# A pause between pairs of scatters in the expert tiles, in place of waits for h products

### Which function is being tuned?

```python
x = x + attention(layernorm(x))          # 32 batches, 256 rows, 8 heads
# experts, u = layernorm(x) as 8192 rows of 128
gates = sigmoid(u @ centroids.T)
topk_vals, topk_idx = top_k(gates, 2)
gates = mask / sum(mask)
h = gelu(u @ W1[e] + b1[e])              # 128 -> 512
outs = h @ W2[e] + b2[e]                 # 512 -> 128
x = x + einsum('ne,end->nd', gates, outs)
```

### Which lines change?

In every later tile (4 to 38) the waits for h products go, and POOL runs an addition of 128 x 256 fp32 values into the unused tile `rest` after the scatters 1 and 3, as the early tiles do with a memset. Ahead of each addition stands a wait for the pause before it; in the loop its value is worked out from the tile's number. The early tiles keep their memset.

```diff
+            steady = [0]
+
+            def pause_at(count):
+
+                wait(pool, paused, count)
+                pads = pad_rows[:, 0:2, 0:D]
+                pool.tensor_tensor(rest[:, 0:2 * D].rearrange("p (c d) -> p c d", d=D), pads, pads, ALU.add).then_inc(paused, 1)
...
                     for c in range(SLOTS // P):
-                        if not t.early and c > 0 and not (t.fixed and n + 3 >= FFN_TILES):
-                            products = 4 * (n + 3) + c if t.fixed else pool.to_reg(4 * (n + 3) + c)
-                            pool.wait_ge(const_ready, 3)
-                            pool.wait_ge(h_psum, products)
                         pool.indirect_dma_start(
                             comb_rows, bass.IndirectOffsetOnAxis(gate_row[r][:, c, 1:2].bitcast(I32), 0),
                             res[r][:, c * P:(c + 1) * P], None, bounds_check=last_row,
                             oob_is_err=False).then_inc(added[r], 16)
-                        if t.early and c % 2 == 1:
-                            pause()
+                        if c % 2 == 1:
+                            if t.early:
+                                pause()
+                                steady[0] = pauses[0] - 2 * (n + 1) if c == 3 else None
+                            else:
+                                pause_at(2 * n + steady[0] + c // 2)
```

### What did one profiled run look like?

How to read it: one execution, slowest core, us unless ns; L and a number is a source line. 1 busy time by engine, 2 the same in 40 slices (tenths; PEclk the granted TensorE clock), 3 DMA queues, 4 the chain that set the end, 5 groups by cost and what they waited for, 6 DMA issues and landing times.

```text
span 695.9 us, 14685 instructions
## 1 busy us (share of the span) xinstructions
PE 585.2 (84%) x3993; PEld 450.5 (65%) x3993; DVE 535.3 (77%) x1588; ACT 469.4 (67%) x872; POOL 426.4 (61%) x485
## 2 busy tenths in 40 slices
PE   8799989999999989998766979669999999999200
PEld 7576666666666666666545767558788888888100
DVE  6778899999999999989656687445777777777274
ACT  3356777777777777766659867457888888888000
POOL 5313436777787777768685688764566666666600
PEclk9979999999999999999989999898999999999755
DMA  5636535645545654544165568787887787786099
GB/s 132 174 92 176 144 119 166 174 147 162 151 139 152 175 168 130 151 133 124 63 199 175 168 202 222 207 222 211 239 258 223 235 244 238 233 239 199 12 402 322
DMA packets 107570, 127.33 MB, mean 183 GB/s; under 512 B 19949, under 2 KB 86009, under 8 KB 106496
## 3 DMA queue, kind: packets, MB, share of 16 engines
q1 hardware_dynamic: 89600, 105.34, 51.9%
q0 software_dynamic: 9088, 16.94, 7.4%
q10 hardware_dynamic: 8832, 4.46, 2.2%
HBM read 69.26 MB, written 33.72 MB: 148 GB/s over the span
## 4 chain that ended last, share of the span: by engine, by line
PE 26%; POOL 9%; DMA 7%; issue 4%; DVE 4%; ACT 2%; SPq 2%; POOLq 0%; DVEq 0%; ACTq 0%
PE ps_max L1006 4%; PE ps_max L1008 4%; PE ps_max L1007 4%; POOL slots L608 3%; POOL comb L677 3%; DMA probs<-comb 3%; PE ps_route L1057 2%; PE ps_st L1006 2%; PE ps_proj L1065 2%; PE ps_st L1008 2%; PE ps_st L1007 2%; DMA comb<-probs,gate_row 1%; POOL rest L573 1%; DMA probs<-slots 1%; DMA slots<-pad_rows 1%
## 5 line engine op out<-in xcount | busy, mean ns | idle before, releaser
L677 POOL DMA_INDIRECT comb<-probs,gate_row x156 | 155.4, 996 | 86.0 <-issue 39.9
L706 ACT ACTIVATE probs<-ps_st 128x512 f32<-128x512 f32 x256 | 147.6, 593 | 72.9 <-PE ps_st L867 71.7
L1096 DVE TENSOR_REDUCE row_max<-ps_max 128x2 f32<-128x512 f32 x256 | 173.3, 684 | 26.2 <-PE ps_max L855 22.4
L1365 DVE TENSOR_TENSOR k_stack<-probs,k_stack 128x512 fp32r<-128x512 f32 x156 | 108.1, 693 | 74.1 <-ACT k_stack L805 72.1
L608 POOL DMA_INDIRECT slots<-y_row,slot_idx x128 | 126.5, 988 | 62.4 <-issue 38.2
L855 PE MATMUL ps_max<-k_stack,q_stack 96*128 96x256 f32 x512 | 129.9, 338 | 27.2 <-DVE row_max L1096 24.5
L855 PEld LDWEIGHTS ps_max<-k_stack,q_stack 96*128 96x128 f32 x512 | 80.0, 194 | 76.7 <-DVE row_max L1096 50.8
L867 PE MATMUL ps_st<-q_stack,k_stack 128*128 128x256 f32 x512 | 104.5, 287 | 2.5 <-ACT probs L706 2.3
L867 PEld LDWEIGHTS ps_st<-q_stack,k_stack 128*128 128x128 f32 x512 | 79.5, 191 | 6.0 <-ACT probs L706 4.3
L802 ACT ACTIVATE probs<-ps_st,b_cur 128x512 f32<-128x512 f32 x78 | 53.9, 691 | 24.4 <-DMA b_cur<-b_all 15.4
L885 PE MATMUL ps_av<-probs,v_aug 128*32 128x256 f32 x1024 | 68.5, 385 | 0.0
(11 more groups left out here) (180 smaller groups left out, 1254.8 us busy)
## 6 DMA issues: line engine op xcount, KB each, us to landing
q_stack<-w_split SPq DMA_DIRECT2D x78, 512.0 KB, 5.3
probs<-slots SPq DMA_DIRECT2D x39, 260.0 KB, 5.1
q_stack<-q_hi SPq DMA_DIRECT2D x64, 128.0 KB, 2.7
k_stack<-k_hi SPq DMA_DIRECT2D x64, 128.0 KB, 3.0
probs<-comb SPq DMA_DIRECT2D x8, 1024.0 KB, 7.9
X<-in_L_attn_x_dram SPq DMA_DIRECT2D x16, 256.0 KB, 3.3
q_stack<-q_lo SPq DMA_DIRECT2D x32, 128.0 KB, 2.9
k_stack<-k_lo SPq DMA_DIRECT2D x32, 128.0 KB, 2.9
```

The source lines that it names most:

```text
L677: pool.indirect_dma_start(comb_rows, bass.IndirectOffsetOnAxis(gate_row[r][:, c, 1:2].bitcast(I32), 0), res[r][:, c * P:(c + 1) * P], None ...
L706: act.activation(probs[slot % 2][:, h, :, :], ps_st[h % 2][:], ACT.Exp, scale=DK ** -0.5).then_inc(exp_done, 1)
L1096: dve.tensor_reduce(row_max[slot % 2][:, sc, 2 * hp:2 * hp + 2], ps_max[k % 2][:], AX.X, ALU.max).then_inc(smax_reduced, 1)
L1365: dve.tensor_tensor(lo, x, hi.bitcast(F32), ALU.subtract).then_inc(s, 1)
```

### How long did it take before?

| what | value |
|---|---|
| median of three runs | 699.91 us |
| the profiled execution: its own time, and the span of its trace | 697.64 us, 695.9 us |
| busy: PE, DVE, ACT, POOL | 84%, 77%, 67%, 61% |
| 156 scatters of line 677 on POOL | 155.4 us, 996 ns each |
| steady expert stage, 450 to 640 us | PE busy 183.28 us of 190, granted clock 0.98 |
| from 640 to 661 us | PE busy 8.06 us, POOL 14.24 us |
| eight loads of `comb`, from issue to landing | 7.9 us each (median) |

### Did it help?

Slower: a run takes 3.2% more time than it did.

The changed kernel takes 718.95 us (median of ten runs, 717.32 to 726.15); the kernel before took 697.44 us in the ten runs beside it. The ratio is 1.0317, with a 95% interval of 1.0276 to 1.0358: slower by 21.5 us between the medians. The run of 726.15 us was a slow one and is left out of the ratio. The profiled execution after took 715.4 us with a span of 713.6 us, 17.7 us more than the span before.

What follows compares the result with a forecast made beforehand. TensorE was taken to bound the expert tiles at 6.38 us a step, with the end hanging on the last scatter. Tail pauses +2.6 us and regained lateness -1.2 us gave +1.4 us, or 701.3 us, between 699.0 and 704.5.

Steps and rivals of the forecast that it cites:

- TensorE sets the pace, and taking the waits away shortens no step: Later expert tiles: TensorE busy in nine tenths or more of slices, 6.38 us a step; removing h waits shortens none.
- A tile takes POOL 6.2 us with two pauses, so it just keeps up: Later tiles: four scatters of 1.29 us plus two pauses at 0.52 us, 0.2 us under the step before register work.
- The 0.65 us: Price of one addition in a pause; with 0.17 us idle, in place of 0.30 us, a pause adds some 0.52 us.
- The twelve last scatters with five pauses take 2.6 us more: Tail from tile 36 to the last scatter: five pauses at 0.52 us each add 2.6 us.
- The 1.2 us that POOL was late at the third tile from the end come back: Tile 36: scatter 0 started 1.2 us after the result because of h waits; regained if POOL is idle then.
- the 1.4 us that the prediction's sum gave: Predicted net delay at the end of the kernel: +2.6 us for tail pauses, -1.2 us regained at tile 36.
- The prediction's own way to a slower end, 704.3 us: Register work takes a tile to 6.4 us or more, or a late stall persists; POOL reaches tile 36 some 3 us late.
- The few us that scatters sent back to back after the attention part might give back: Right after attention: thinner scatters could relieve the loads there and give back a few us; given little chance.

### Why was the prediction wrong?

The main cause of the loss: the additions that were put in as pauses, and the scatters around them, run beside the subtraction on VectorE that makes h_lo, the low half of h, and reads two SBUF tiles. An addition or a scatter that starts while the subtraction runs is held up, and so is a subtraction that meets an addition. POOL then needs 6.85 us on average for a tile's four scatters and two pauses, over the step of 6.38 us that TensorE sets, is 13 us late at the third tile from the end, and the read-back of the scattered rows waits for it. With one operand of that subtraction moved to PSUM, and every pause left in, the kernel took 698.67 us, as fast as the kernel before (ratio 1.0006, 0.9975 to 1.0037), against 718.95 us; the same edit without the change gave 0.3% (ratio 0.9970, 0.9939 to 1.0002).

- **TensorE sets the pace, and taking the waits away shortens no step.** Right. With the waits gone and no pauses the time was 699.16 us, ratio 1.0006 (0.9979 to 1.0034).
- **A tile takes POOL 6.2 us with two pauses, so it just keeps up.** This is the step that failed. The figure was right for a POOL that nobody disturbs: near the end, when VectorE makes no h_lo any more, a pair of scatters with its pause took 3.08 us, 6.16 us a tile. But the prices were added up as if POOL worked alone. In the expert tiles the addition took 813 ns on average and not 634, and a scatter 1063 ns and not 983: 2 x 0.18 + 4 x 0.08 = 0.68 us a tile, where only 0.2 us were spare. The 0.65 us came from additions in the attention stage, the last of them before the first of those subtractions.
- **The twelve last scatters with five pauses take 2.6 us more.** Right: 16.70 us against 14.17, 2.5 us.
- **The 1.2 us that POOL was late at the third tile from the end come back.** This hung on POOL being idle then, which it was not. The term had the wrong sign: POOL was 13.1 us late there. Even without the hold-ups, with the operand in PSUM, it was 1.75 us late, and the last scatter came 3.0 us later after the last result than before, not the 1.4 us that the prediction's sum gave. With neither waits nor pauses POOL was still 0.75 us late, so the waits had cost 0.5 us there, not 1.2; and the twelve scatters, which took 14.61 us in place of 14.17, took that 0.5 us away again.
- **The prediction's own way to a slower end, 704.3 us.** It had POOL fall behind, which is what happened, but by the register work for the wait ahead of each addition, or by one stall that it can't make up. The register work does not show: a scatter that started at 539.91 us and took 0.97 us was followed by its addition at 540.89. Nor was it one stall: POOL was 2.9 us behind at tile 10, 9.6 at tile 20 and 15.3 at tile 30. And it was priced at 3 us, where POOL took 6.90 us a tile from tile 4 to tile 36 where it took 6.44 before, and 32 tiles at 0.46 us make 15 us. With the 2.5 us of the last pauses that makes up the 17.7 us between the two profiled executions. VectorE also waited for late scatters (10 waits, 21.5 us in all, where there was one of 9.3 us), but that followed from POOL's lateness and does not add to this sum.
- **The few us that scatters sent back to back after the attention part might give back.** Nothing of it shows: the scaling of tile 10 started at 474.85 us, before at 474.55.

The old waits for h products were read as a mere brake. They also started a scatter ahead of the subtraction that follows from the same product, and so mostly clear of the last one: 993 ns on average for a scatter with them, 1128 ns with neither waits nor pauses. That alone cost no time, since POOL had the slack; the pauses took the slack. With waits and pauses together the time was 718.94 us, so the waits can't keep POOL clear once it is late.

The Trainium skill, page "SBUF — State Buffer", section "Who interferes with whom", states that a VectorE instruction with two SBUF inputs contends with a GpSimd instruction that reads SBUF, and not with one that only writes it. The traces agree: additions, which read, took up to 1134 ns; 70 memsets in their place, which only write, took 562 to 583 ns and the kernel 701.62 us (a part of that gain is that they are also shorter); and with one operand in PSUM no addition took over 643 ns.

### What carries over to other kernels?

Before an operation is added to POOL, lay its timeline beside VectorE's for one steady step: if VectorE's operation reads two SBUF tiles, price POOL's as held up by it unless it only writes, and compare the sum with the step. Being a few per cent under the pace is hardly any slack: going from 3% under to 7% over turned a cost of some 3 us at the end into 17.7 us, since arrears add up over every tile and are paid at the end. As a pause an operation that only writes was safer here, and an operand in PSUM took the conflict away altogether.

### What did the runs show of the hardware?

The indirect scatters, too, are stretched by a VectorE subtraction of two SBUF tiles: 1063 ns on average in the changed kernel, 1128 ns without waits and pauses, up to 1.5 us, and 983 ns once one operand came from PSUM. It is the scatter that starts while the subtraction runs that is held: without waits and pauses 94 such scatters took 1202 ns on average, and the other 48 no more than 984 ns.

For the addition it goes both ways: the subtraction took up to 1214 ns beside the additions, where it took 691 to 695 ns in the kernel before between 480 and 620 us. Beside scatters alone it is hardly held: with neither waits nor pauses it never took more than 750 ns, and beside scatters and memsets never more than 717 ns.
